# A recurrent convolution over rows: the normalised rows stored in natural order instead of as three planes

## The diff under test

Each normalised row of an image is stored as it comes, 100 samples and 8 zeros (108 = 3 x 36). ScalarE (and VectorE, which helps with the first chunk of each chain) then normalises an image's 3 rows in one operation with unit steps at both ends. `xn_row` gives VectorE's `input_row` the same values as before in the same order, now read in steps of three elements (12 bytes).

```diff
+    ROW = M * K
-        xn = per_chain(lambda n: sb(n, [C, NS, R, M, S]), "xn")
+        xn = per_chain(lambda n: sb(n, [C, NS, R, G * ROW]), "xn")
         def xn_row(c, n):
             k, r = divmod(n, R)
-            return xn[c][:, k % NS, r, :, :]
+            return xn[c][:, k % NS, r, :].rearrange("p (s m) -> p m s", m=M)
-        def image_planes(c, k, b):
-            rows = xr[c][:, k % XS, b, :].rearrange("p (r w) -> p r w", w=W)
-            at = K * b
-            return (rows[:, :, 0:W:M],
-                    rows[:, :, 1:W].rearrange("p r (k m) -> p r m k", m=M)[:, :, 0:2, :],
-                    xn[c][:, k % NS, :, 0, at:at + U],
-                    xn[c][:, k % NS, :, 1:M, at:at + U - 1])
+        def image_rows(c, k, b):
+            return (xr[c][:, k % XS, b, :].rearrange("p (r w) -> p r w", w=W),
+                    xn[c][:, k % NS, :, ROW * b:ROW * b + W])
                 for b in range(first, end):
-                    x0, x12, xn0, xn12 = image_planes(c, k, b)
-                    scale, shift = norm[c][:, g % 2, 0, b:b + 1], norm[c][:, g % 2, 1, b:b + 1]
-                    nc.scalar.activation(xn0, x0, ACT.Identity, scale=scale, bias=shift)
-                    last = nc.scalar.activation(xn12, x12, ACT.Identity, scale=scale, bias=shift)
+                    rows, rows_n = image_rows(c, k, b)
+                    last = nc.scalar.activation(rows_n, rows, ACT.Identity,
+                                                scale=norm[c][:, g % 2, 0, b:b + 1],
+                                                bias=norm[c][:, g % 2, 1, b:b + 1])
                 for b in range(HELP, G):
-                    x0, x12, xn0, xn12 = image_planes(c, 0, b)
-                    scale, shift = norm[c][:, 0, 0, b:b + 1], norm[c][:, 0, 1, b:b + 1]
-                    nc.vector.tensor_scalar(xn0, x0, scale, shift, ALU.mult, ALU.add)
-                    last = nc.vector.tensor_scalar(xn12, x12, scale, shift, ALU.mult, ALU.add)
+                    rows, rows_n = image_rows(c, 0, b)
+                    last = nc.vector.tensor_scalar(rows_n, rows, norm[c][:, 0, 0, b:b + 1],
+                                                   norm[c][:, 0, 1, b:b + 1], ALU.mult, ALU.add)
```

More of the change, by code:

```diff
@@ L116, in conv_scan_kernel @@
         mean_ps, variance_ps = one_ps[:, 0:G], one_ps[:, G:2 * G]
-        spare = xn[1][:, NS - 1, :, :, :].rearrange("p r m n -> p (r m n)")
+        spare = xn[1][:, NS - 1, :, :].rearrange("p r n -> p (r n)")
         w_raw = spare[:, 0:TAPS * C].rearrange("p (t j o) -> p j t o", t=BLOCKS, j=M)
@@ L568, in _ @@
                 for slot in range(NS - c):
-                    last = clear(xn[c][:, slot, :, :, :])
+                    last = clear(xn[c][:, slot, :, :])
             last.then_inc(pads_cleared, 1)
@@ L742, in _ @@
                     make_weights()
-            last = clear(xn[1][:, NS - 1, :, :, :])
+            last = clear(xn[1][:, NS - 1, :, :])
             last.then_inc(pads_cleared, 1)
```

## The program it belongs to

```python
def step(carry, x_row):
    inp = x_row + carry
    out = jax.nn.relu(conv_row(inp) + bias[None, :, None])   # 9 taps, 4 zeros at each side
    return (out, out)
# gn: (v - mean) / sqrt(var + eps), over 4 channels x 36 x 100 of each image
x = x + _L0_conv_ref(_gn(x), L0_conv_kernel, L0_conv_bias)
```

## Baseline

| what | us |
|---|---|
| median of 3 runs | 2239.76 (2232.01 to 2241.88) |
| the profiled execution | 2240.13 |
| its span in the trace | 2238.1 |
| TensorE matmul busy | 2059.2 (92%) |
| VectorE busy | 1872.3 (84%) |
| ScalarE busy | 1619.0 (72%) |
| GpSimd busy | 545.6 (24%) |
| VectorE normalising 198 elements with stride 3 (L710), median / longest of 6 | 0.442 / 2.012 |
| mean granted TensorE clock | 0.972 of full |

### Its profile

The page is one execution under the profiler, slowest core; times in us unless marked ns, Lnnn a source line. Parts: engine busy times, 40 slices in busy tenths (PEclk is TensorE's granted clock), DMA queues, the critical chain, the costliest instruction groups (busy, mean ns, idle before and its releaser), DMA issues.

```text
span 2238.1 us, 27433 instructions
## 1 busy us (share of the span) xinstructions
PE 2059.2 (92%) x8694; PEld 1641.9 (73%) x8694; DVE 1872.3 (84%) x3399; ACT 1619.0 (72%) x2902; POOL 545.6 (24%) x295
## 2 busy tenths in 40 slices
PE   0659989999999999999999999999999999999985
PEld 0347777777787777777787777777778888888864
DVE  6568878888898888888898888888898888888873
ACT  5547878878858888888867888888766556556541
POOL 0011222222222222222222222222222222222221
PEclk7769989999999999999999999999999999999998
DMA  9372555454535554644634554554442342342221
GB/s 356 152 272 94 191 173 199 139 197 161 181 135 185 177 177 165 210 162 141 224 134 149 188 199 147 187 198 142 160 143 100 111 145 98 111 146 97 89 89 44
DMA packets 218543, 356.26 MB, mean 159 GB/s; under 512 B 5280, under 2 KB 201888, under 8 KB 218400
## 3 DMA queue, kind: packets, MB, share of 16 engines
q1 hardware_dynamic: 218400, 354.51, 46.0%
HBM read 236.52 MB, written 117.96 MB: 158 GB/s over the span
## 4 chain that ended last, share of the span: by engine, by line
PE 60%; ACT 19%; issue 10%; DVE 8%; DMA 2%; DVEq 0%; ACTq 0%; POOLq 0%; POOL 0%; SPq 0%
PE y_ps L337 36%; PE one_ps L337 13%; PE minus_ps L337 11%; ACT positive L470 6%; ACT xn L449 4%; DVE z L673 4%; ACT unused L490 3%; ACT xn L448 3%; DMA stat_in<-in_x 2%; ACT unused L495 2%; ACT positive L469 1%; DVE bn L578 0%; DVE part L652 0%; DVE ends L693 0%; DVE y_ps L655 0%
## 5 line engine op out<-in xcount | busy, mean ns | idle before, releaser
L320 POOL TENSOR_TENSOR xr<-positive,xr 128x800 f32<-128x800 f32 x288 | 544.1, 1889 | 1686.4 <-DVE middle L684 1197.6
L337 PE MATMUL y_ps<-ends,w 128*128 128x264 f32 x3456 | 804.1, 387 | 34.0 <-DVE y_ps L657 33.8
L337 PEld LDWEIGHTS y_ps<-ends,w 128*128 128x128 f32 x3456 | 653.2, 190 | 160.9 <-DVE y_ps L657 37.7
L337 PE MATMUL y_ps<-e,w 128*128 128x272 f32 x1728 | 471.5, 410 | 79.3 <-ACT positive L470 72.6
L449 ACT ACTIVATE xn<-xr,norm 128x198 f32<-128x198 f32 x762 | 498.8, 655 | 0.0
L337 PEld LDWEIGHTS y_ps<-e,w 128*128 128x128 f32 x1728 | 316.2, 192 | 216.3 <-issue 101.8
L337 PE MATMUL one_ps<-middle,w 128*128 128x272 f32 x1728 | 453.5, 399 | 0.0
L337 PE MATMUL minus_ps<-middle,w 128*128 128x272 f32 x1728 | 443.3, 392 | 0.0
L469 ACT ACTIVATE positive<-y_ps 128x272 f32<-128x272 f32 x288 | 155.6, 540 | 386.0 <-DVE z L673 375.4
L448 ACT ACTIVATE xn<-xr,norm 128x102 f32<-128x102 f32 x762 | 393.8, 517 | 1.4 <-DVE norm L640 1.4
L673 DVE SCALAR_TENSOR_TENSOR z<-y_ps,xn 128x864 f32<-128x864 f32 x280 | 295.6, 1056 | 116.8 <-PE y_ps L337 81.8
(11 more groups left out here) (61 smaller groups left out, 811.3 us busy)
## 6 DMA issues: line engine op xcount, KB each, us to landing
stat_in<-in_x SPq DMA_DIRECT2D x128, 900.0 KB, 5.1
xr<-in_x SPq DMA_DIRECT2D x96, 1200.0 KB, 8.4
out<-xr SPq DMA_DIRECT2D x96, 1200.0 KB, 5.2
xn<-in_taps SPq DMA_DIRECT2D x1, 576.0 KB, 10.3
bias_col<-in_bias SPq DMA_DIRECT2D x1, 0.5 KB, 10.8
```

The source lines that it names most:

```text
L320: nc.gpsimd.tensor_tensor(x_row(c, n), positive[c][:, :, :], x_row(c, n), ALU.add).then_inc(row_final[c], 1)
L337: return nc.tensor.matmul(bank, weight, moving, start=start, stop=stop, skip_group_check=True)
```

## Measured

Run time went up by 1.3%.

| | before | after |
|---|---|---|
| median us (4 runs each) | 2238.88 (2232.01 to 2241.88) | 2266.79 (2265.46 to 2268.38) |
| ratio of the times, 95% interval | 1 | 1.0129 (1.0104 to 1.0154) |
| the profiled execution / its span, us | 2240.13 / 2238.1 | 2265.46 / 2263.5 |
| ScalarE busy, us | 1619.0 (72%) | 1283.6 (57%) |
| VectorE busy, us | 1872.3 (84%) | 1944.7 (86%) |

What follows compares the result with a forecast made beforehand. TensorE was taken to bound the kernel past the start. 10 us from the middle, 2.5 us twice at the start and a few more while filling made about 17: 2240 - 17 = 2223 us, range 2195 to 2268, faster 0.58.

Steps and rivals of the forecast that it cites:

- I take the price as unchanged: On VectorE, z's 864 elements of xn read in steps of three still take 1056 ns, at no extra cost.
- The way to slower: Strided operand costs VectorE 0.45 ns an element; z takes 1.4 us, half of 280 x 0.39 us reaches the end: 2275 us; slower 0.23.
- ScalarE's saving: One instruction fewer per image and chunk on ScalarE: 670 ns at most, 0.5 us saved 762 times, about 380 us of work.
- the start: Each chain's first row waits for five images on ScalarE, 5.9 us; 2.5 us saved twice, a few more in the filling phase.
- The 10 us for the middle: Over 1200 us before 1600 us, TensorE's idle share falling from 2.5% to 1.0% would give 18 us; 10 counted on.
- The part of the prediction that said so: On ScalarE, the two sum passes of 1.8 us that delay the positive part in many steps stay.

## Looking back

### Why the prediction was wrong

I had predicted 2223 us (2195 to 2268) and a gain; the kernel took 2266.8 us against 2238.9 before, at the upper edge of the range and on the other side of the kernel before.

**The main cause.** VectorE's sum of y and the normalised row, z, reads its 864 normalised elements in steps of three, and takes 1328 ns instead of 1056, 280 times. With that read alone, and ScalarE's work as before, the kernel was 38 us slower (2277.94 against 2240.05 us, ratio 1.0182) and z took 1331 ns. With the other half alone, one operation an image and unit steps in the read, z took 1056 ns and the kernel was 7.8 us faster (2232.27 against 2240.05, ratio 0.9972). So the read is the loss, and ScalarE's new work isn't.

**The step that failed: "I take the price as unchanged".** The forecast put the cost of z's new read at nothing; it was 0.272 us in each of 280 z. I had the step from VectorE's own normalisation, which reads in steps of three at 442 ns for 198 elements. That operation has one tensor to read; z has two, y from PSUM and the row from SBUF. Nor had I a row of it in unit steps to set beside it. The one-tensor operations here don't show the price at step three: the normalisation took 354 and 442 ns for 102 and 198 elements, which by my estimate makes some 535 ns for 300, and the unit-step operation for 300 took 578 after the change; the copy of 864 elements that opens each group took 1052 ns on average in unit steps and 966 in steps of three, while z went the other way. What holds for a read in one kind of operation did not carry to another. The rows of before had a sign of a price, ScalarE's 1.44 ns an element in steps of three against 0.99 in unit steps. I gave that to the slower side and took the milder sign for the forecast.

**The way to slower was the right one, a little too large.** I had priced z at 1.4 us, with half of 280 x 0.39 us reaching the end (on top of 2223 that is 2278 us; I had written 2275). Half was about right. Against the kernel that differs in the read alone, z's 76 us cost 34.5 us (2266.79 less 2232.27, from two comparisons in which the kernel before took 2238.88 and 2240.05), and TensorE's wait for the positive part in 400 to 2100 us went from 23.2 to 59.0 us, 35.8 more. The timelines say why half: each step has two z, one for each chain. The first stands in a line of waits (TensorE's last products, z, the positive part in 0.55 and 0.91 us, TensorE's next products), and in the timelines, with the read in steps of three TensorE waits 0.32 us there in every step shown, where none is listed with the read in unit steps. Its waits at the other chain's z are the same 0 to 0.5 us with either read, and that z's loss comes out of VectorE's own waits for products, 43.6 us instead of 76.4 from 400 to 2100 us. Three steps take 43.72 us instead of 42.92, 0.27 us more a step. Over the 240 z that began between 370 and 2115 us in the kernel with the read in unit steps, the kernel after fell back by 31.6 us, 0.26 us for each two. Had I taken 0.27 us as z's loss, that half would have given 2223 + 38 = 2261 us.

**ScalarE's saving was sized well, its worth was not.** The new operation takes 628 ns (I had at most 670), and ScalarE's busy time fell by 335 us (I had about 380). Of that I counted 17 us as gain; one operation an image and unit steps in the read, alone, gave 7.8 us (0.14% to 0.42% of the time). In that kernel's profiled execution the z that had begun at 372.0 us began at 368.7, and the one that had begun at 1588.2 began at 1581.0: 3.3 us up to there where I had counted about 7 for the start, and 3.9 over the middle where I had counted 10.

The 10 us for the middle came from a comparison with the last stretch, where ScalarE was busy 63% and TensorE idle 1.0%. But with ScalarE down at 394 of 600 us (66%) from 400 to 1000 us, TensorE's idle time only fell from 14.8 to 13.3 us there. The last stretch has no sum passes from 1630 us on, and that is another thing than a less busy ScalarE: the passes stand in ScalarE's order before the second chain's positive part in many steps, and the change leaves them there. In three steps from 1010 to 1053 us of the kernel with one operation an image and unit steps they stand there in two, and TensorE then waits 0.49 and 0.25 us for that positive part; in the third they come before both positive parts, and no wait is listed. From 1700 to 2100 us, without passes, this wait has no row at all there, against 2.6 us in the kernel before. The part of the prediction that said so was right, and 10 us was still too much. z's wait for the normalised rows, 30.0 us from 400 to 2100 us, vanished, but its wait for TensorE's products rose from 47.6 to 73.0 us.

Of the start, the first row's normalisation fell from 4.9 to 2.8 us on ScalarE, near the 2.5 us that I had counted as saved. The first z of the kernel nevertheless began at 76.3 us instead of 76.4 after the change. TensorE's rows before and then after say why:

```profile
58.66 7.65 PE L337 MATMUL one_ps<-w 128*128 128x512 f32 x14 [0.26 <-DVE stat L619]
67.14 1.64 PE L337 MATMUL y_ps<-e,w 128*128 128x272 f32 x6 [0.83 <-DVE e L679]
```

```profile
58.22 9.22 PE L334 MATMUL one_ps<-w 128*128 128x512 f32 x14 [0.26 <-DVE stat L616]
67.27 1.54 PE L334 MATMUL y_ps<-e,w 128*128 128x272 f32 x6
```

The first row's products stand in TensorE's order behind 14 products of the weights that nothing reads. Before, TensorE was idle only 0.83 us between the two, and that is all that an earlier row could win there. After, the 14 also took 9.22 us instead of 7.65: from 61 to 64 us TensorE's granted clock was 0.50 of full, 1.2 GHz, where it was 0.92 on average before. That need not be the change's doing, since in the kernels with the read in unit steps and in steps of two it was 0.82 and 1.00 in the same 3 us. The prediction had put the start on ScalarE's path alone.

**What stays open.** Why the two-tensor operation pays and the copy doesn't, at step three, wasn't isolated: whether it is the second operand as such, or that the other comes from PSUM. Nor was the step parted from the form of the read, which at steps three and four goes three times over the same stretch and at one and two only once. Step two cost z nothing (1058 ns), step four cost 0.66 us (1716 ns).

The Trainium skill, page SBUF — State Buffer, section Door 1: The DMA port swizzle, has 16-byte lines of which at least two hits are needed for full bandwidth. By that, step two of 4-byte elements is free and steps three and four are not, and z agrees (1058, 1326 and 1716 ns). The copy agrees at steps two and four but not at three (1048, 944 and 1207 ns, against 1048 in unit steps). The same passage says that one can stride for free up to 4 fp32; at steps three and four, z doesn't agree with that, and the measurement decides.

### What to carry to other kernels

A layout change moves strides from one engine's operand to another's: price the operand on the engine that is nearer to the critical path, and in the very operation (one tensor or two, SBUF or PSUM) that will read it. Here 335 us off an engine with idle time gave 8 us, and 76 us onto the one that opens each row cost 35. If the trace has no row for that operation with that step, widen the range on that side rather than take the price from a neighbour.

An engine's busy share in another stretch is no measure of what unloading it is worth, if the stretch also lacks the instructions that stand in front of the wait. And a saving in front of one engine is worth no more than the idle time of the engine behind it: some 2 us saved at the start met 0.83 us of idle TensorE.

### What was not expected of the hardware

- VectorE's two-tensor sum of 864 elements (fp32, one operand in PSUM, one in SBUF) took 1058, 1058, 1326 and 1716 ns (medians) with the SBUF operand in steps of one, two, three and four elements.
- The copy of 864 elements took 1048, 1048, 944 and 1207 ns at the same steps (medians of 8): faster at three than at one. The two operations don't share a rule.
- ScalarE's normalisation of 300 elements took 628 ns in one unit-step operation and 655 + 517 ns in two with steps of three. How much of that is the operation less and how much the step wasn't separated.
